# Packing two numbers per tile into one register of TensorE's sequencer, and taking them apart there

**Profiler page.** One profiled execution on the slowest core, in us unless ns is written; L12 is line 12 of the kernel. 1 busy time (PEld: TensorE's weight loads), 2 busy tenths in 40 slices (PEclk: granted clock), 3 DMA queues, 4 the chain that ended last, 5 costly groups with the idle time before them and its releaser, 6 DMA issues.

```text
span 4213.8 us, 104774 instructions
## 1 busy us (share of the span) xinstructions
PE 2771.6 (66%) x25643; PEld 2119.9 (50%) x25651; DVE 2750.2 (65%) x4634; ACT 1799.0 (43%) x4371; POOL 2838.0 (67%) x2481
## 2 busy tenths in 40 slices
PE   0388888888804777776777767777545452676564
PEld 0266666666603655554555545555333331566343
DVE  9533333333307999997878867887688874888554
ACT  0133343333403766765666656666322221444000
POOL 0477777777714888887999979999799995000000
PEclk9999999999955555555555555555555555555555
DMA  1233333333364777775555545555699993333564
GB/s 30 80 131 131 132 132 131 131 132 131 129 34 132 214 206 205 209 206 155 158 163 157 163 123 163 158 161 160 187 320 322 320 321 89 80 87 86 175 194 138
DMA packets 744796, 671.55 MB, mean 159 GB/s; under 512 B 286862, under 2 KB 639499, under 8 KB 744716
## 3 DMA queue, kind: packets, MB, share of 16 engines
q1 hardware_dynamic: 704716, 541.63, 45.1%
q0 software_dynamic: 40000, 128.96, 8.4%
HBM read 460.39 MB, written 209.72 MB: 159 GB/s over the span
## 4 chain that ended last, share of the span: by engine, by line
POOL 45%; issue 30%; DVE 10%; PE 7%; DMA 4%; SPq 2%; POOLq 1%; ACT 1%; DVEq 0%; ACTq 0%
POOL work L544 28%; POOL rec_d L569 16%; DMA rowbuf<-dplace_d 3%; PE acc L1364 3%; SPq L428 1%; DVE key L773 1%; DVE H L972 1%; DVE work L999 1%; DVE work L1076 1%; DVE early L1062 1%; POOL Rr L593 1%; PE W L1322 1%; POOLq L580 1%; DVE dplace L791 1%; DVE dplace L775 1%
## 5 line engine op out<-in xcount | busy, mean ns | idle before, releaser
L544 POOL TENSOR_TENSOR work<-work,xg 128x512 f32<-128x512 f32 x1632 | 2019.5, 1309 | 309.9 <-ACT work L640 281.9
L972 DVE TENSOR_REDUCE H<-work 128x64 f32<-128x1024 f32 x816 | 999.6, 1225 | 267.1 <-POOL work L544 253.8
L569 POOL DMA_INDIRECT rec_d<-work,pos_i x782 | 751.6, 961 | 238.4 <-issue 238.0
L1364 PE MATMUL acc<-work,ohd 128*128 128x147 bf16 x4080 | 693.8, 325 | 138.4 <-DVE work L1014 122.3
L1308 PE MATMUL TX<-T,early 128*128 x9792 | 490.3, 177 | 435.3 <-ACT xg L681 224.5
L1308 PEld LDWEIGHTS TX<-T,early 128*128 128x128 bf16 x9792 | 407.0, 108 | 602.7 <-ACT xg L681 283.1
L640 ACT ACTIVATE work<-W 128x512 f32<-128x512 f32 x1224 | 666.8, 604 | 37.5 <-PE W L1357 24.1
L1357 PE MATMUL W<-wstack,early 99*128 99x256 bf16 x2448 | 617.2, 407 | 3.0 <-ACT work L640 2.9
L1364 PEld LDWEIGHTS acc<-work,ohd 128*128 128x128 bf16 x4080 | 469.9, 140 | 257.0 <-issue 186.7
L659 ACT ACTIVATE work<-acc 128x384 bf16<-128x384 f32 x408 | 213.7, 524 | 496.9 <-DVE acc L987 496.9
L1247 PE MATMUL acc<-w2s,early 128*128 128x256 f32 x1568 | 382.1, 387 | 10.5 <-DVE work L860 4.1
(11 more groups left out here) (229 smaller groups left out, 3370.5 us busy)
## 6 DMA issues: line engine op xcount, KB each, us to landing
early<-gathers_d SPq DMA_DIRECT2D x408, 256.0 KB, 2.7
ohd<-ohd_d SPq DMA_DIRECT2D x816, 128.0 KB, 2.5
work<-rec_d SPq DMA_DIRECT2D x204, 512.0 KB, 4.7
gathers_d<-early SPq DMA_DIRECT2D x204, 256.0 KB, 4.0
early<-gathers_d SPq DMA_DIRECT2D x408, 128.0 KB, 2.9
rowbuf<-place_d SPq DMA_DIRECT2D x204, 128.0 KB, 3.9
ohd_d<-ohd SPq DMA_DIRECT2D x204, 128.0 KB, 3.7
rowbuf<-dplace_d SPq DMA_DIRECT2D x204, 128.0 KB, 2.9
```

The source lines that it names most:

```text
L544: return eng.tensor_tensor(w, w, xi, ALU.mult)
L569: pool.indirect_dma_start(rec_d, bass.IndirectOffsetOnAxis(pos_i[0:m, k:k + 1], 0), rec32[0:m, r, k % CK, :], None).then_inc(s_sc[r], 16)
L972: V.tensor_reduce(msg[:, u, :, :], wr[:, u, :, :].rearrange("p q (o i) -> p q o i", o=F), AX, ALU.add)\
L1364: return T.matmul(out, one_hots, x, start=False, stop=False, skip_group_check=True)
```

**Starting point.**

| | us |
|---|---|
| median of three runs | 4209.34 (4202.73 to 4210.49) |
| profiled execution | 4215.64 |
| its span in the profile | 4213.8 |
| busy: GpSimd (POOL) | 2838.0 (67%) |
| busy: TensorE (PE) | 2771.6 (66%) |
| busy: VectorE (DVE) | 2750.2 (65%) |
| busy: ScalarE (ACT) | 1799.0 (43%) |

**Task.**

```python
def _nnconv(x, src, dst, edge_attr, Wn, bn, Wr, b, n_nodes):
    w = jax.nn.relu(edge_attr @ Wn + bn).reshape(E, f_in, f_out)
    msg = jnp.einsum('ei,eio->eo', x[src], w)
    sums = jax.ops.segment_sum(msg, dst, num_segments=n_nodes)
    cnt = jax.ops.segment_sum(jnp.ones((E,), dtype=x.dtype), dst, num_segments=n_nodes)
    return sums / jnp.maximum(cnt, 1.0)[:, None] + x @ Wr + b
...
# L1: w_edge = (relu(edge_attr @ W1 + b1) @ W2 + b2), then the same einsum and segment_sum, batch norm, relu
# L2: tmp = x[col][col]; out = segment_sum(tmp, row)
# L3: agg = zeros.at[dst].add(x[src]); return agg * (in_deg ** -0.5)[:, None]
x = _layernorm(x + L0(x)); x = _layernorm(x + L1(x))
x = _layernorm(x + L2(x)); x = _layernorm(x + L3(x))
```

**Patch.** VectorE, once and ahead of phase 0, writes one number per tile, `accumulator column * 2048 + table column`, where it wrote two. TensorE's sequencer loads 16 registers at the start of a turn of four groups. Ahead of each use it computes four low parts (`& 2047`) and four high parts (`>> 11`) with register arithmetic. The multiplications and their addresses are unchanged.

```diff
-MULTI = 2 * UN * GT
+HIGH = 2048
...
-        calls = sb("calls", [1, TURNS, 2, MULTI // 2], i32)
+        calls = sb("calls", [1, TURNS, UN * GT], i32)
...
+            link(V.tensor_scalar(calls[:].rearrange("a i k -> a (i k)"), homes[:, 0:TURNS * UN * GT], HIGH, None, ALU.mult))
+            own = sources[:, PAD:PAD + NT].rearrange("a (i k) -> a i k", k=UN * GT)
+            V.scalar_tensor_tensor(calls[:, 0:IT, :], own, PIECES * F, calls[:, 0:IT, :], ALU.mult, ALU.add)\
+                .then_inc(s_calls, 1)
...
+            def turn_calls(table, i):
+
+                return nc.values_load_multi_w_load_instructions(
+                    table[0:1, bass.ds(i, 1), :].rearrange("a i k -> a (i k)"), engines=[mybir.EngineType.PE],
+                    min_val=0, max_val=(NB * SLOT + 1) * HIGH - 1,
+                    skip_runtime_bounds_check_because="blocks are numbered below that")[1]
+
+            def lower_part(called):
+
+                return [pe.snap(v & (HIGH - 1)).with_bounds(max_val=PIECES * F * NB) for v in called]
+
+            def upper_part(called):
+
+                return [pe.snap(v >> (HIGH.bit_length() - 1)).with_bounds(max_val=NB * SLOT) for v in called]
...
                 def step(t, u):
-                    if u % 2 == 0:
-                        regs[0] = nc.values_load_multi_w_load_instructions(
-                            calls[0:1, bass.ds(t.i, 1), u // 2, :].rearrange("a i k -> a (i k)"), engines=[mybir.EngineType.PE],
-                            min_val=0, max_val=home(NB),
-                            skip_runtime_bounds_check_because="blocks are numbered below that")[1]
-                    k = GT * (u % 2)
+                    if u == 0:
+                        regs[0] = turn_calls(calls, t.i)
+                    called = regs[0][GT * u:GT * u + GT]
                     if behind(t, u, 0) and ph == 5:
-                        last_rows(*behind(t, u, 0), regs[0][k:k + GT])
+                        last_rows(*behind(t, u, 0), lower_part(called))
                     elif behind(t, u, 0):
-                        sources_in(ph, *behind(t, u, 0), regs[0][k:k + GT])
+                        sources_in(ph, *behind(t, u, 0), lower_part(called))
                     before = behind(t, u, 1)
                     if ph < 3 and before:
                         linear(ph, *before)
                     if behind(t, u, LAG):
-                        k = 2 * GT + GT * (u % 2)
-                        scatter(ph, *behind(t, u, LAG), wide, regs[0][k:k + GT])
+                        scatter(ph, *behind(t, u, LAG), wide, upper_part(called))
```

More of the change, by code:

```diff
@@ L172, in gnn_kernel @@
         turned_i = sb("turned_i", [P, NCH, P], i16)
-        last_calls = sb("last_calls", [1, IT + 1, 2, MULTI // 2], i32)
+        last_calls = sb("last_calls", [1, IT + 1, UN * GT], i32)
         homes = sb("homes", [1, 2 * PAD + NT], i32)
@@ L927, in _ @@
                 V.tensor_scalar(dlt[:, :, j], dblk[:], float(j), None, ALU.is_equal)
[L928 to L937, removed]
+            link(V.tensor_scalar(calls[:].rearrange("a i k -> a (i k)"), homes[:, 0:TURNS * UN * GT], HIGH, None, ALU.mult))
+            own = sources[:, PAD:PAD + NT].rearrange("a (i k) -> a i k", k=UN * GT)
+            V.scalar_tensor_tensor(calls[:, 0:IT, :], own, PIECES * F, calls[:, 0:IT, :], ALU.mult, ALU.add)\
+                .then_inc(s_calls, 1)
+            rows_of = starts[:, PAD:PAD + (IT + 1) * UN * GT]
+            sums_of = sources[:, PAD - 2 * GT:PAD - 2 * GT + (IT + 1) * UN * GT]
+            both = last_calls[:].rearrange("a i k -> a (i k)")
+            link(V.tensor_scalar(both, sums_of, SLOT * HIGH, None, ALU.mult))
+            V.scalar_tensor_tensor(both, rows_of, PIECES * F, both, ALU.mult, ALU.add).then_inc(s_calls, 1)
             dve.wait_ge(s_calls, 2)
@@ L1435, in step @@
                 def step(t, u):
[L1436 to L1441, removed]
+                    if u == 0:
+                        regs[0] = turn_calls(last_calls, t.i)
+                    called = regs[0][GT * u:GT * u + GT]
                     if behind(t, u, 0):
-                        rows_by_destination(t.i, u, wide, regs[0][k:k + GT])
+                        rows_by_destination(t.i, u, wide, lower_part(called))
                     if behind(t, u, 2):
                         far_t, v = behind(t, u, 2)
-                        scatter_rows(far_t.i, v, wide, regs[0][2 * GT + k:2 * GT + k + GT])
+                        scatter_rows(far_t.i, v, wide, upper_part(called))
                 turns(pe, step, 2)
```

**After the run.** The kernel now needs 6.8% more time.

| | before | after |
|---|---|---|
| median | 4206.03 us (4202.36 to 4210.49, 4 runs) | 4493.85 us (4492.57 to 4494.89, 4 runs) |
| ratio after / before | | 1.0684, 95% interval 1.0665 to 1.0702 |

The kernel is 288 us slower; 4181 us were forecast, in a range from 4150 to 4222.

What follows compares the result with a forecast made beforehand. The prediction took GpSimd to bound phases 2 and 3 (phase 1 alike) and VectorE phase 0, with TensorE's sequencer mattering chiefly in phase 5. Gains of 20 (phase 5), 3 (phase 4) and 5 us (phase 0) took 4209 to 4181 us, range 4150 to 4222.

Steps and rivals of the forecast that it cites:

- the gap of 0.90 us: Phase 5: idle time before the first of two groups, where 16 registers are loaded; removing it 51 times gains at most 46 us.
- the bound of 25 ns for a register operation: Phase 5: about 65 instructions in 1.61 us, so 32 new operations cost at most 0.8 us a turn, 41 us, partly hidden.
- nothing counted in phases 1 and 2: Phases 1 and 2: GpSimd busy throughout phase 2, phase 1 alike; an earlier TensorE only waits longer, so no change.
- 3 us gained in phase 4: Phase 4: a gap of 0.84 us exists, but VectorE's one-hot matrix ends it, so only 3 us counted.
- 5 us gained in phase 0: Phase 0: perhaps 5 us, since VectorE is busy for 211.79 of 220 us and at most 4% can go.
- The other side of the forecast: Phase 5 mainly: operations cost 40 ns, none hidden, sequencer the limit; about 4235 us; slower by over 0.2% had chance 0.19.

**Why the prediction was wrong.**

**The main cause.** Taking the packed numbers apart costs TensorE's sequencer more than the loads that it saves. In the trace, with the 58 ns that pass between two register instructions, a loop body of eight groups of phase 2 spent 11.69 us on register instructions before and 17.28 after, 5.59 more, while the two loads that are gone give back 2.33. That is 3.3 us a body (2.9 in phase 4 and 3.0 in phase 5). In phases 4 and 5 the sequencer was already the limit, so all of it shows in the period, the time that a body takes (12.04 to 15.13 us and 10.79 to 13.92), 149 of the 279 us between the spans. In phases 1 and 2 it wasn't the limit and has become it (19.63 to 21.2), 72 us. Phase 3 lost 11 us, and phase 0 lost 50 that this sum alone doesn't explain. The larger part of the cost is the AND: 4.3 us a body against 1.4 for the shift. With one load a turn and no unpacking the kernel took 4126.7 us; with the AND added 4341.7; with the shift added instead 4144.4; with both, which is the change, 4493.9. The parts don't add up in time, since the AND first uses up the room that the sequencer had in phases 1 and 2 under GpSimd's 19.6 us (the period is 19.70 with the AND alone): the shift, worth 18 us alone, is worth 152 on top of the AND. With nothing packed and both loads kept, the AND alone made the kernel before take 4593.6 us.

**Right: in phase 5 the sequencer is the limit and the load is what stands in the gap of 0.90 us.** The load is 1.107 us long. Without every second one, and without unpacking, the kernel was 81 us faster, and no idle time put down to issue was left in the loop of phase 5 (65.5 us before). The forecast put at most 46 us on phase 5; its loop gave back 1.1 us a body, some 28 us, and phase 4's 1.8, some 45, at a higher granted clock there (0.74 against 0.53).

**Wrong, and the step that failed: the bound of 25 ns for a register operation, 0.8 us a turn for the 32 of the unpacking.** It came from phase 5, from the time outside the gap, shared out evenly among matrix multiplications, weight loads and register instructions. They are not alike: in the trace the multiplications that fetch rows start about 27 ns apart when their operands are ready, while a register instruction takes 32 ns (one operation) to 74 ns (six additions and small multiplications) and another 58 ns pass before the next; the 47 register instructions of a body of phase 5 took 5.34 us before, 114 ns each. An even share can't bound the dearest kind in a mix. And one written operation isn't one instruction: the built program fuses several additions, multiplications or divisions into one, but an AND stands alone and splits its neighbours, 24 more instructions a turn for 16 ANDs, while 16 additions in their place gave 1. Unpacking cost 2.7 us a turn in phase 5 and 2.8 in phase 2, not 0.8.

**Wrong: nothing counted in phases 1 and 2, because GpSimd is busy all the time there.** That bounds what the change can gain, not what it can lose. The sequencer's register instructions and loads, which no busy time shows, already took 16.35 us of a body. Where the sequencer is the limit in these phases, the period is their sum plus 1.5 to 1.6 us (21.2 against 19.61 in the kernel after, 22.3 against 20.65 with the AND in the kernel before, 20.8 against 19.33 with a multiplication and a subtraction for the AND). So some 1.7 of the 19.6 us were left as room against an increase of 3.3; the rest, 1.6 us a body, is what came. In phase 3, with fewer multiplications to issue, the increase almost fitted: 19.59 to 19.89 us.

**Wrong: 3 us gained in phase 4, because what ends the gap there is VectorE's one-hot matrix.** VectorE is named for the gap of 0.84 us, but the sequencer's register instructions and loads took 10.94 of the 12.04 us of a body, and the period stayed 1.1 to 1.3 us above that sum as it rose to 13.86. So the sequencer was the limit here too, or next to it. The phase lost 79 us.

**Wrong: 5 us gained in phase 0.** It lost 50 us. Here VectorE was busy for 211.79 of 220 us and still the phase grew from 24.22 to 26.42 us a body. In the trace VectorE, which waited there for its own work alone before, now also waits for ScalarE, 33.9 us over the loop; with one load a turn and the AND it was 24.1 us, with two loads and the AND 11.8, in the order in which the phase grew (by 2.2, 1.7 and 0.5 us a body). What makes ScalarE late isn't settled. The sequencer's sum of register instructions and loads alone doesn't explain it: with one load a turn and the AND the period was 25.97 at a sum of 18.2 us, with two loads and the AND 24.74 at a sum of 21.5. Where in the turn the sequencer is late may matter there; that isn't shown, and stays open.

**The other side of the forecast.** The way to a slower kernel was named rightly, a register operation that costs more and isn't hidden, because the sequencer is itself the limit. It was sized at 40 ns an operation and for phase 5 almost alone, 4235 us. In fact the 64 written operations of a body cost 5.59 us in phase 2, 87 ns each, and all phases but the third, which lost 11 us, had clearly too little room for them.

**What to carry to other kernels.**

Before registers are traded for arithmetic on them, add up the sequencer's own instructions of a loop body from the trace, with the time between them: here 58 ns for each, which no duration and no busy share shows. A body whose sum is near its period has no room, even where another engine is busy all of the time; a fully busy engine elsewhere limits the gain of such a change, not the loss (phase 2 grew from 19.63 to 21.20 us a body though GpSimd had been busy for 100 of 100 us). Look at what an expression becomes in the built program: an operation that isn't put into the fused register instructions, as the AND here, costs its own instruction and the splitting of those beside it.

**What the runs showed of the hardware.**

- A load of 16 registers from SBUF took 1.107 us on TensorE's sequencer (median; the shortest 1.100), 69 ns a register. In phase 0, with two loads a turn, it took 1.229 us on average, and 1.280 with the AND added; with one load a turn 1.106. Not explained.
- A fused register instruction of six additions and multiplications by 2 mostly took 74 ns, a single addition or AND 32 to 36 ns. Two divisions by 2048 among the six made it 113 to 138 ns. A multiplication by 2048 and a subtraction in place of a multiplication by 2 and an addition made it 154 to 158 ns. From the end of one register instruction to the start of the next 58 to 59 ns passed. The register operations differ several times over in cost.
- With the AND, phase 0 took less time with two loads a turn (24.74 us a body) than with one (25.97), although the sequencer's register instructions and loads then take 3.3 us more. Not explained.
